# Deformable convolution beside attention: output halves in the column groups, source rows from both ends inward

**Profiler page.** The page is one execution under the profiler, slowest core; times in us unless marked ns, Lnnn a source line. Parts: engine busy times, 40 slices in busy tenths (PEclk is TensorE's granted clock), DMA queues, the critical chain, the costliest instruction groups (busy, mean ns, idle before and its releaser), DMA issues. The chain is left out here.

```text
span 634.5 us, 13534 instructions
## 1 busy us (share of the span) xinstructions
PE 524.6 (83%) x5665; PEld 348.7 (55%) x5665; DVE 310.0 (49%) x444; ACT 296.9 (47%) x544; POOL 144.8 (23%) x121
## 2 busy tenths in 40 slices
PE   2408889899899989997999999999989799934594
PEld 1105666666556655664666566656665554422464
DVE  2125555675646566646666565535472541112124
ACT  1214535566466557565656655456554423312210
POOL 4200042033303341414331333300340330031000
PEclk9957768999979999999999999779999855575569
DMA  9499795784548456755763774545600000003806
GB/s 215 88 197 196 182 234 134 171 192 101 135 114 179 94 136 153 165 128 127 162 155 80 169 164 104 135 113 135 154 3 9 2 1 0 8 2 70 236 3 132
DMA packets 32282, 75.79 MB, mean 119 GB/s; under 512 B 21718, under 2 KB 23639, under 8 KB 25879
## 3 DMA queue, kind: packets, MB, share of 16 engines
q1 hardware_dynamic: 27336, 72.85, 50.0%
q10 hardware_dynamic: 4880, 2.01, 1.3%
HBM read 64.69 MB, written 7.01 MB: 113 GB/s over the span
## 5 line engine op out<-in xcount | busy, mean ns | idle before, releaser
L708 DVE TENSOR_TENSOR wring<-stage 96x640 f32<-96x640 f32 x192 | 159.8, 861 | 109.8 <-ACT stage L557 99.2
L877 PE MATMUL psum<-wring,zring 96*64 96x160 f32 (+4 forms) x1728 | 149.6, 310 | 19.4 <-DVE wring L708 19.4
L877 PEld LDWEIGHTS psum<-wring,zring 96*64 96x64 f32 x1728 | 117.3, 150 | 47.1 <-issue 44.7
L749 PE MATMUL psum<-kT,qT 64*128 64x512 f32 (+2 forms) x192 | 89.3, 576 | 16.3 <-ACT prob L613 8.4
L583 ACT ACTIVATE pT<-psum 128x512 f32<-128x512 f32 (+2 forms) x96 | 46.8, 488 | 92.9 <-PE psum L762 92.4
L564 ACT ACTIVATE zring<-psum 96x768 f32<-96x768 f32 x64 | 51.5, 805 | 80.7 <-PE psum L844 80.7
L673 DVE TENSOR_REDUCE negmax<-psum 128x1 f32<-128x128 f32 (+3 forms) x64 | 48.5, 758 | 74.0 <-PE psum L752 73.4
L844 PE MATMUL psum<-kern,img 64*32 64x192 f32 x1536 | 63.1, 364 | 6.4 <-ACT zring L564 4.1
L749 PEld LDWEIGHTS psum<-kT,qT 64*128 64x128 f32 x192 | 34.4, 207 | 47.5 <-issue 35.1
L762 PE MATMUL psum<-const,prob 128*128 128x128 f32 x288 | 52.5, 295 | 6.0 <-ACT pT L583 6.0
L613 ACT ACTIVATE prob<-psum,negmax 128x128 f32<-128x128 f32 (+3 forms) x64 | 47.0, 734 | 5.9 <-DVE negmax L673 5.0
(11 more groups left out here) (116 smaller groups left out, 579.0 us busy)
## 6 DMA issues: line engine op xcount, KB each, us to landing
stage<-near SPq DMA_DIRECT2D x192, 288.0 KB, 4.7
w<-in_w SPq DMA_DIRECT2D x1, 2080.0 KB
tok<-in_x SPq DMA_DIRECT2D x8, 256.0 KB, 5.7
img<-img SPq DMA_DIRECT2D x8, 256.0 KB, 3.2
images<-img SPq DMA_DIRECT2D x8, 256.0 KB, 3.8
w<-in_w SPq DMA_DIRECT2D x1, 2048.0 KB
near<-tents SPq DMA_DIRECT2D x32, 45.0 KB
shifts<-offT SPq DMA_DIRECT2D x8, 128.0 KB, 4.9
```

The lines of the kernel that those rows point to most:

```text
L708: dve.tensor_tensor(rows[:, ky, :, place], stage[0:KX, q % STG, ky, 1:, :], stage[0:KX, q % STG, ky, 0, :].unsqueeze(1).to_broadcast([KX, ...
L749: pe.matmul(psum[:, score_bank(t, a) + h, 0:n], qT[:, t * P:(t + 1) * P], kT[:, h * HB:h * HB + n], start=True, stop=(h < t // 4))
L877: ins = pe.matmul(psum[C * e:C * e + C, 2 + half, (lo % 16) * W:(lo % 16 + n) * W], zring[0:KX, q % ZRING, i % 2 * 2 + e, ky * C:(ky + 1) ...
```

**Timings so far.**

| what | value |
|---|---|
| times, three runs | 639.39, 647.9, 652.45 us |
| profiled execution | 636.32 us, span 634.5 us |
| mean granted TensorE clock | 0.856 |
| PE, DVE, ACT busy | 524.6, 310.0, 296.9 us of the span |
| convolution matmuls (L877) | x1728, busy 149.6 us, 310 ns mean |
| VectorE weights (L708) | x192, busy 159.8 us, 861 ns mean |
| idle before L708 / before L554 | 109.8 us (99.2 for ACT L557) / 16.6 us (DMA stage<-near) |
| three loads of one piece (stage<-near) | 288 KB each, 4.7 us to landing |
| eviction of a conv bank (L573) | 0.68 us, two for each image |
| column tents of the first pieces start | 39.04, 43.07, 47.08, 51.13 us |
| fold (L887) of two images in a row starts | 260.25, 318.76 us |

**Computes.**

```python
x = x + _L0_conv_ref(_gn(x), kernel, bias, offset_w, offset_b)
t = _to_tokens(x)                                # 1024 tokens of 64
t = t + _L1_attn_ref(_ln_t(t), Wq, bq, Wk, bk, Wv, bv)   # causal softmax attention
t = t + _L1_ffn_ref(_ln_t(t), gate_w, gate_b, weight1, weight2)  # 32 experts, top 8 tokens each

def _deform_conv(x, kernel, bias, offset_w, offset_b):
    offsets = conv(x, offset_w) + offset_b       # dy, dx for 9 taps of each pixel
    py, px = row + ky + dy, column + kx + dx
    val = bilinear sample of x at (py, px), zero outside the image
    return einsum('bhwkc,kcf->bhwf', val, kernel.reshape(9, C, F)) + bias
```

**Change tried.** The two column groups of TensorE now hold the upper and the lower half of the output rows. Rows come in pairs i and 31-i, from both ends inward, so one PSUM bank holds an image, and images alternate between banks 2 and 3. conv_back becomes four transposes without a sum. The ring of weights becomes a whole image, filled in the order of TURN, and weights and column tents run four and five pieces ahead. In memory, the attention's pT is packed, att lies in oT's place and pm in the logits', and the constant for the distances is shortened. A wait of image b on the tokens' sum moves from image b-1 to b-2.

```diff
...
-    STG, RING, ZRING = 3, 4, 3
-    RROWS = RING * BR
-    DIAG = (RROWS + 1) * W
-    WN = K * REACH * RROWS * W
+    STG, ZRING = 3, 3
+    RROWS = H
+    W_AHEAD = 4
+    TURN = [g // 2 if g % 2 == 0 else PIECES - 1 - g // 2 for g in range(PIECES)]
+    WN = K * REACH * RROWS
+    PT_AT, PT_ALL = (0, 5 * P, 11 * P, 18 * P), NCH * K * P
...
-        wring = sb("wring", [P, WN + DIAG])
+        wring = sb("wring", [P, WN, W])
         zring = sb("zring", [P, ZRING, BR, K * C])
-        conv_sb = sb("conv_sb", [P, 2 * HB])
+        conv_sb = sb("conv_sb", [P, HB])
...
+        def conv_bank(b):
+
+            return 2 + b % 2
+
         def add_to_tokens(dve, b, done):
             x1 = tok[:, b, :, :].rearrange("p t f -> p (t f)")
             dve.tensor_tensor(x1, psum[:, 3, :], x1, ALU.add).then_inc(done, 1)
+
+        def add_halves_to_tokens(dve, b, done):
+            x1 = tok[:, b, :, :].rearrange("p (h q) f -> p q h f", h=2)
+            dve.tensor_tensor(x1, psum[:, conv_bank(b), :].rearrange("p (q h f) -> p q h f", h=2, f=C), x1,
+                              ALU.add).then_inc(done, 1)
...
-                taps = near[b, p, K * kx:K * kx + K, :].rearrange("a n -> (a n)").unsqueeze(0)
+                taps = near[b, TURN[p], K * kx:K * kx + K, :].rearrange("a n -> (a n)").unsqueeze(0)
...
-        def conv_leave(act, b, half):
-
-            act.wait_ge(f["mm"], 2 * PIECES * b + (10 if half == 0 else 2 * PIECES))
+        def conv_leave(act, b):
+
+            act.wait_ge(f["mm"], 2 * PIECES * (b + 1))
             if b > 0:
                 act.wait_ge(f["xo"], b)
-            act.activation(conv_sb[:, half * HB:(half + 1) * HB], psum[:, 2 + half, :], ACT.Identity,
-                           bias=kbias[:, 1:2]).then_inc(f["conv_ok"], 1)
+            act.activation(conv_sb[:, :], psum[:, conv_bank(b), :], ACT.Identity,
+                           bias=kbias[:, 0:1]).then_inc(f["conv_ok"], 1)
...
             for n in range(NU):
                 if n == 0 and alive(b - 1):
-                    conv_leave(act, b - 1, 1)
+                    conv_leave(act, b - 1)
                 if alive(b):
-                    if n == AT_HALF:
-                        conv_leave(act, b, 0)
                     for g in range(PIECES):
                         q = PIECES * b + g
                         if n == AT_Z[g] + 1 and q + 2 < NG4:
                             keep_rows(act, q + 2)
                         for step in range(2):
-                            if n == AT_TENTS[g] + step and q + 3 < NG4:
-                                column_tents(act, q + 3, step)
+                            if n == AT_TENTS[g] + step and q + W_AHEAD + 1 < NG4:
+                                column_tents(act, q + W_AHEAD + 1, step)
...
-            rows = wring[0:KX, 0:WN].rearrange("p (k d r) -> p k d r", k=K, d=REACH)
-            place = slice(q % RING * PW, (q % RING + 1) * PW)
+            rows = wring[0:KX].rearrange("p (k d r) w -> p k d (r w)", k=K, d=REACH)
+            before, g = q // PIECES - 1, q % PIECES
+            place = slice(TURN[g] * PW, (TURN[g] + 1) * PW)
             if ky == 0:
                 dve.wait_ge(f["tx"], q + 1)
-                if q >= RING:
-                    dve.wait_ge(f["mm"], 2 * (q - RING + 1) + 2)
+                if before >= 0:
+
+                    dve.wait_ge(f["mm"], 2 * PIECES * before + 4 * (min(g // 2 + 1, 3) + 1))
...
-                        q = PIECES * b + g + 2
+                        q = PIECES * b + g + W_AHEAD
                         if 0 <= n - AT_PAIR[2 * g] < K and q < NG4:
                             weights(dve, q, n - AT_PAIR[2 * g])
...
-                    add_to_tokens(dve, b - 1, s["x1"])
+                    add_halves_to_tokens(dve, b - 1, s["x1"])
...
-                        row = HALO - e + BR * g + 2 * n + e
+                        row = HALO + (2 * g if n == 0 else H - 2 - 2 * g)
                         ins = pe.matmul(psum[W * kx:W * kx + W, e, n * K * C:(n + 1) * K * C],
                                         img[C * e:C * e + C, b % 2, row, :], kern[C * e:C * e + C, kx, :],
                                         start=True, stop=True)
 
             found = []
             for ky in range(K):
-                for half in range(2):
-                    for e in range(2):
-                        y = 2 * i + e
-                        first = y - ky - 1
+                for y in (i, H - 1 - i):
+                    first = y - ky - 1
+                    for half in range(2):
                         lo, hi = max(first, 16 * half), min(first + REACH, 16 * half + 16)
                         if lo < hi:
-                            found.append((e, ky, half, lo, hi, lo - first, (e, half) not in touched))
-                            touched.add((e, half))
+                            found.append((y, ky, half, lo, hi, lo - first, half not in touched))
+                            touched.add(half)
             return found
 
         def conv_pair(pe, b, i, touched):
 
-            g, q = i // 2, PIECES * b + i // 2
+            g = i // 2
             if i % 2 == 0:
-                pe.wait_ge(f["z_sb"], q + 1)
-                pe.wait_ge(f["w_ok"], K * (PIECES * b + min(g + 1, PIECES - 1) + 1))
-            if i == 0 and b > 0:
-                pe.wait_ge(f["conv_ok"], 2 * b - 1)
-            if i == 6 and b > 0:
-                pe.wait_ge(s["x1"], ONE + b)
-            for e, ky, half, lo, hi, d, opens in row_products(i, touched):
-                at = ((ky * REACH + d) * RROWS + lo % RROWS) * W
+                pe.wait_ge(f["z_sb"], PIECES * b + g + 1)
+            if i % BR == 0:
+                pe.wait_ge(f["w_ok"], K * (PIECES * b + min(g + 4, PIECES)))
+            if i == 0 and b > 1:
+                pe.wait_ge(s["x1"], ONE + b - 1)
+            for y, ky, half, lo, hi, d, opens in row_products(i, touched):
+                at = (ky * REACH + d) * RROWS + lo
                 n = hi - lo
-                ins = pe.matmul(psum[C * e:C * e + C, 2 + half, (lo % 16) * W:(lo % 16 + n) * W],
-                                zring[0:KX, q % ZRING, i % 2 * 2 + e, ky * C:(ky + 1) * C],
-                                wring[0:KX, at:at + n * DIAG].rearrange("p (n s) -> p n s", s=DIAG)[:, :, 0:W],
+                ins = pe.matmul(psum[C * half:C * half + C, conv_bank(b), (lo % 16) * W:(lo % 16 + n) * W],
+                                zring[0:KX, (PIECES * b + g) % ZRING, y % 2 + (2 if y >= H // 2 else 0), ky * C:(ky + 1) * C],
+                                wring[0:KX, at:at + (n - 1) * (RROWS + 1) + 1:RROWS + 1, :],
                                 start=opens, stop=True, skip_group_check=True)
             ins.then_inc(f["mm"], 1)
 
         def conv_back(pe, b):
 
-            pe.wait_ge(f["conv_ok"], 2 * b + 2)
-            for t in range(NT):
-                ins = pe.matmul(psum[:, 3, t * C:(t + 1) * C], conv_sb[:, t * P:(t + 1) * P], fold, start=True, stop=True)
+            pe.wait_ge(f["conv_ok"], b + 1)
+            for q in range(NT // 2):
+                ins = pe.transpose(psum[:, conv_bank(b), q * P:(q + 1) * P], conv_sb[:, q * P:(q + 1) * P], ident)
             ins.then_inc(f["xo"], 1)
...
-                for q in range(3):
+                for q in range(W_AHEAD + 1):
...
-                for q in range(2):
+                for q in range(W_AHEAD):
...
```

More of the change, by code:

```diff
@@ L52, in constants @@
     yall = ((r + 2)[:, None, None] + BR * np.arange(NT)[None, :, None] - np.arange(BR * NCH)[None, None, :]).reshape(P, -1)
-    kinds = np.zeros((P, KINDS, PW))
+    kinds = np.zeros((P, PW + REACH))
     tap = p % 32 - K * K
     for q in np.flatnonzero((tap >= 0) & (tap < K * K)):
-        kinds[q, 0] = np.arange(PW) % W + tap[q] // K - 1
-    kinds[:, 1:] = (np.arange(REACH) - REACH // 2)[None, :, None]
+        kinds[q, :PW] = np.arange(PW) % W + tap[q] // K - 1
+    kinds[:, PW:] = np.arange(REACH) - REACH // 2
     negx = -w[:, None].astype(np.float64)
-    fold = (p[:, None] % C == np.arange(C)[None, :]) * 1.0
-    parts = dict(ident=ident, same=same, diff=diff, half=half, negx=negx, kinds=kinds.reshape(P, -1), fold=fold, mask=mask,
+    parts = dict(ident=ident, same=same, diff=diff, half=half, negx=negx, kinds=kinds, mask=mask,
                  xbase=xbase, yall=yall)
@@ L110, in build @@
         logits = [logit_rows[:, g, :] for g in range(NG)]
-        pm = sb("pm", [P, NG, T])
+        pm = logit_rows
         with ExitStack() as conv:
@@ L159, in __init__ @@
         self.s_near = sem("s_near")
-        self.s = {n: sem("p_" + n) for n in ("pad0 x_t raw_lo raw_hi st mv grp gcp vv rs1 rstd nmr pn off_mm off_sb t_raw t_abs "
+        self.s = {n: sem("p_" + n) for n in ("pad0 x_t raw_lo raw_hi st mv grp gcp vv rs1 rstd nmr pn off_mm off_sb t_col t_raw t_abs "
                                              "t_ok mx m1 m2 m3 m4").split()}
@@ L189, in keep_tents @@
         sync.wait_ge(self.s["t_ok"], b + 1)
```

(30 more changed lines are left out.)

**Outcome.** Change in run time: +12.0%.

The changed kernel takes 715.94 us (median of ten, 710.98 to 719.97) beside 644.56 us for the kernel before on the same chip: a ratio of 1.1198, 95% interval 1.115 to 1.1246. The profiled execution took 712.43 us. Executions of one kernel can fall into shorter and longer ones some per cent apart, and ratios leave the longer ones out, so they can differ a little from the quotient of the medians (here 1.111).

A forecast was written before the change was run, and what follows sets the result against it. The prediction took TensorE to bound the middle of the run, at a granted clock of 1.00. Its sum was 648 - 10 + 36 + 10 = 684, taken as 680 us because part may be absorbed; range 648 to 706.

The forecast's parts named there:

- where the path runs: Middle images: ScalarE, in order, waits at step 15 for tents from step 7's offsets, about 6 us; TensorE's score waits.
- the term of 36 us for the waits of six images: Six images with attention: one ScalarE wait of about 6 us in each, 6 x 6 = 36 us added.
- the wait at step 15 itself: Next image's first piece: loads start at 290.35, there near 295.5, step 15 comes at 289.21; ScalarE waits about 6 us.
- the start: First image: convolution needs four pieces instead of two, some 4 us each, plus the same wait; about 10 us more.
- the gain: Folding back: 16 matmuls, 2.0 us, become four transposes, 0.7 us; saves 1.3 us an image, some 10 us in all.

**Why the prediction was too low.**

**The cause of the outcome.** The forecast was 680 us, at most 706; the kernel took 715.94. An image is handled in eight pieces of four source rows, in 36 steps. The distances of a piece (near tents) are stored to HBM and loaded again, ScalarE makes column tents from them, VectorE makes the weights, and TensorE uses these in the convolution. The change makes the column tents five pieces ahead of the convolution instead of three. The loads of these pieces could not move with them, since what they wait for did not move. With the old convolution put back and only the longer look-ahead (and its ring) kept, the kernel took 714.74 us, 1.113 times the kernel before; the whole change gave 1.120. With all of the change kept, the ring too, but the look-ahead one piece shorter and TensorE's waits for weights made exact, it took 645.22 us, beside 648.97 us for the kernel before in the same session. Exact waits alone do not explain that, since the run with the old convolution had its own exact waits and lost all the same. So the look-ahead is the loss of 71 us. The new column groups, the inward order, the alternating banks and the transposes cost nothing and won nothing that these runs can tell.

**Right: where the path runs.** The prediction said that ScalarE, in order, would stand at step 15 before tents whose loads hang on offsets made at step 7, and that TensorE's scores would wait behind it. The trace shows it: near tents ready at 263.16, loads issued at 267.62, column tents at 274.09, the score at 275.11. In the Trainium skill, DMA: Bandwidth & Descriptors, section "Two DMAs through the same engine are not ordered", the issuing engine has to wait for the first transfer's completion before it issues one that reads its bytes. The trace agrees: the last store is issued at 265.70, and the load that reads it 1.92 us later.

**The step that failed: the term of 36 us for the waits of six images.** It counted one wait of 6 us in each. Images 1 to 6 lost 69 us together (12.6, 9.0, 13.1, 12.5, 13.4 and 8.4). What the sum lacked was a second wait, at step 2. There the load of piece 5 stands in the transfer queue behind the copy of the next normalised image, which waits for GpSimd. GpSimd was done at 306.56, the copy was issued at 306.58, the load at 307.77, and the tents began at 315.37, after 4.73 us of waiting. With the old look-ahead these tents were wanted at step 11, and the place in the queue cost nothing. In six images this wait of ScalarE took 33.1 us, and putting the loads before the copy, with nothing else changed, took the kernel from 715.94 to 680.9 us. The prediction checked the new deadline of one piece only, that of the next image's first, while the change moved the deadlines of all eight. By the Trainium skill, DMA: Bandwidth & Descriptors, section "Anatomy of one DMA — SWDGE (gpsimd) path", semaphore waits are made by the issuing sequencer before dispatch. The trace agrees on SyncE's queue, where everything behind the waiting copy is issued only after 306.58.

**Too large: the wait at step 15 itself.** It was forecast at 6 us an image and took 23.0 us in the six, and 3.6 us in the image whose near tents were ready at 263.16 us. The forecast took the round trip from a load that started at 290.35 us in the kernel before, as if the stores had held it. The queue's waits say otherwise, first in the kernel before (288 to 291 us), then in the changed one (266 to 268.5 us):

```profile
SPq L521 <- DVE wring L708: 4.2, 1, 4.2
```

```profile
SPq L534 <- DMA near<-tents: 1.5, 1, 1.5
```

Before, the load waited for VectorE to free its place in the staging buffer, 4.24 us after the last store's issue was over at 286.11; only in the changed kernel do the stores hold it. So the way from near tents to column tents took 10.9 us (263.16 to 274.09) and not the 12.5 that the forecast assumed (283.0 to 295.5). The rest of the difference is that ScalarE came to step 15 later after the near tents, 7.3 us (270.49) instead of 6.2. The forecast of 680 us also equals the time measured with the second wait taken out, 680.9 us, but that is luck: the sum had neither the second wait nor the low clock, and the measured time still holds the low clock (0.84 in a middle image).

**Not in the sum: the granted clock.** The forecast priced waits at their own length. In three middle images TensorE's busy time grew from 54.73 to 60.94 us, at a clock of about 0.84 instead of 0.99. Of the 13.0 us that these images gained, 6.2 are this, and 6.8 are idle time. That it is the clock and not the new column groups is seen when the changed kernel makes the next image's offsets four steps earlier: in an image at 0.97 TensorE was busy 54.66 us, with the same instructions. What lowers the clock was not settled. Windows of the changed kernel around the wait at step 15: stretch and length, busy time of TensorE (PE), its weight loads, VectorE, ScalarE and GpSimd, then the granted clock:

```profile
262.00:264.00 2.00, 2.00 (x13) 1.28 (x11) 0.39 (x1) 2.00 (x4) 0.00 (x0) 1.00 0.03 5
264.00:266.00 2.00, 2.00 (x20) 1.87 (x20) 1.93 (x4) 1.08 (x2) 0.00 (x0) 0.81 0.48 73
266.00:268.00 2.00, 1.43 (x9) 0.69 (x5) 2.00 (x3) 0.00 (x0) 0.00 (x0) 0.50 0.21 33
268.00:270.00 2.00, 2.00 (x29) 1.07 (x30) 1.94 (x4) 0.32 (x1) 1.20 (x2) 0.50 0.50 151
...
272.00:275.00 3.00, 0.00 (x0) 0.00 (x0) 0.06 (x1) 0.91 (x4) 2.58 (x3) 0.50 1.04 237
275.00:280.00 5.00, 4.89 (x18) 2.46 (x18) 1.89 (x3) 1.22 (x5) 0.93 (x2) 0.50 0.98 212
280.00:285.00 5.00, 4.74 (x44) 2.91 (x43) 1.65 (x3) 2.67 (x6) 0.00 (x0) 0.50 0.61 149
285.00:288.00 3.00, 3.00 (x26) 2.22 (x26) 1.93 (x3) 1.19 (x2) 0.00 (x0) 0.50 0.43 95
...
290.00:295.00 5.00, 5.00 (x37) 2.64 (x35) 2.17 (x4) 3.43 (x7) 0.00 (x0) 1.00 0.36 79
```

The clock is at 0.81 between 264 and 266 us, where TensorE is busy 2.00 of 2 us, and at 0.50, 1.2 of 2.4 GHz, from 266 us. That is before the pause (272 to 275), and it stays there until 288. So the pause did not start this fall. The Trainium skill, TensorE: Matmul & The Clock Gate, Part 1, says that activity releases the throttle. These rows show a fall that began while the engine was busy, so it does not follow from that alone. Other runs leave it open. With both waits removed by moving the loads and the offsets, TensorE was idle only 3.57 us an image and the clock still 0.84. With a pause of 3.54 us of ScalarE put in the kernel before, the time rose by 7 to 14 us for 21 us of pauses. With the look-ahead one piece shorter, an execution of 656.22 us had an image at 0.86 with 1.89 us idle. And the kernel before itself had images at 0.92 and 0.86 beside those at 1.00. So removing the idle time does not by itself bring the clock back, and how much of the 6.2 us the waits caused is not shown.

**Right in part: the start.** About 10 us were forecast there, because the convolution needs four pieces instead of two and the first image meets the wait of step 15. The first image ended 13.7 us later than before, 101.66 instead of 87.92. The first convolution matmul did start late, at 55.12 instead of 46.7 us. But with the old convolution put back and the look-ahead kept, it started at 47.81 us and the first image still ended at 102.12. So the late start by itself is not what costs. The waits on loads that follow are there in both, at step 15 of the first image 10.18 us in the changed kernel and 9.67 us with the old convolution.

**Right, and too small to see in the total: the gain.** 1.3 us an image were forecast from the shorter fold, and TensorE's rows of one image show it, the kernel before and then the changed one:

```profile
L887 PE MATMUL psum<-const,conv_sb 128*128 128x64 f32 x16 | 2.0, 278 | 0.0
```

```profile
L897 PE MATMUL psum<-const,conv_sb 128*128 128x128 f32 x4 | 0.7, 286 | 0.0
```

The last image, which has no next one to prepare and so neither wait, took 51.57 us instead of 53.60, and 52.97 us with the longer look-ahead and the old convolution. What comes after the last image took 139.0 us instead of 143.6; no run was made on that.

**What to carry to other kernels.**

A look-ahead moves the deadline of every load, so list for each piece the step at which it is now wanted and the step at which its data can be there; a piece that belongs to the next unit of work hangs on whatever produces that unit. Then read the queue that issues the loads in program order: one transfer that waits on another engine holds back every load behind it. Look ahead only as far as the consumer needs; here exact waits for the pieces that a row pair reads let the look-ahead be one piece shorter, and that removed the loss (645.22 us), without making the kernel faster than before (648.97 us).

**What was not expected of the hardware.**

A round trip through HBM, from near tents ready to column tents begun, took 10.9 us in the changed kernel (263.16 to 274.09): eight stores were issued from 263.19 to 265.70, their landing was awaited until 267.62, and the loads took until 274.09. The granted clock sat at 0.50 from 266 to 288 us of an image, while TensorE was busy 17.5 of these 22 us, and an image with no more idle time than before (3.57 us, 3.80 before) still had a mean clock of 0.84.
